# A mixture-of-experts stage: norm weights applied in the router's copies, rows scaled beside the routing, first weights split early

## The chip, the core and the metric

The program runs on one core of one Trainium2 chip. Its engines run side by side, each in its own order: TensorE (PE; PEld is its weight load), VectorE (DVE), ScalarE (ACT), GpSimd (POOL) and SyncE (SP), which here only issues DMAs. They wait for each other through semaphores, which the kernel sets and waits for by hand. The metric is the time of one execution on the device in microseconds; lower is better.

## The reference

The reference is a four-layer decoder on x (16 x 100 x 256). Each layer adds an attention, a cross attention and a feed-forward block, each on a layer norm of x. The change lies in the last block of the third layer, a small transformer with a mixture of experts of its own. Cut to what matters (S = 16, BATCH = 100, so 1600 tokens of 256):

```
hidden_after_attn = hidden_states + attn_out @ proj_weight.T
x = _ln(hidden_after_attn, ln2_weight, ln2_bias).reshape(-1, H)
probs = softmax(x @ router_weight)                 # 8 experts
top_p, top_i = top_k(probs, 2);  top_p = top_p / sum(top_p)
# each expert takes up to 500 tokens, in order of the tokens
exp_in  = padded_tokens.reshape(8, 500, H)
act     = gelu(einsum('ech,ehf->ecf', exp_in, moe_w1))       # 256 -> 1024
exp_out = einsum('ecf,efh->ech', act, moe_w2)                # 1024 -> 256
moe     = zeros.at[padded_ids].add(exp_out * padded_probs)
return hidden_after_attn + moe
```

## The kernel before, in words

The program is one core's list of stages; at the end of a stage all engines drain. The function `moe_transformer` has two stages, and only the second is changed. It holds the 1600 tokens as 16 blocks `b` of 100 rows (100 partitions x 256). Four blocks make a group `g` of 400 columns for transposed tiles. The four banks of PSUM (`bank0` to `bank3`) are handed out in turn: TensorE claims the next bank once its last reader has freed it, so the order of the claims in `tensor()` decides who waits. In each engine the order is that of the code in `sync()`, `tensor()`, `scalar()`, `vector()` and `gpsimd()`.

The second stage goes like this. SyncE loads the norm's weight and shift as a row (`ln2`), the router's weight, a table `earlier` and the index of the experts; VectorE's first instruction (L781) needs `earlier`. SyncE then clears the buffer of expert rows in DRAM with eight transfers of 500 KB (L901), and behind them loads w1 and w2 of expert 0 (L3067, L3071).

The norm (`Norm`, L192): for each group VectorE measures mean and variance, GpSimd takes the root (L252), VectorE writes the normed rows of even blocks (L245) and ScalarE those of odd ones (L259) into `normed` (`ln_rows` in the trace). Then, block by block, GpSimd multiplies by the weight (L3239), VectorE adds the shift (L3213) and, between, adds the attention's result to the residual (L3215). When a group of blocks is done, TensorE transposes it for the router (L3118, two banks of four transposes for each group); ScalarE copies the first half from its bank (L3162), VectorE the second (L3219). 64 small matmuls make the router's logits. VectorE then does the routing (L795 to L869, with one exponent on ScalarE and 16 small matmuls for the rank). GpSimd waits for the routing, for the clearing and for each block's shift, and scatters each block's rows with two indirect DMAs (L911), 32 in all, into the buffer in DRAM.

The experts come in a pipeline: in turn e, TensorE does the second matmuls of expert e - 3 (`y`, 96 matmuls), the first ones of e - 2 (`h`, 48) and the transposes of the rows of e - 1 (L3108). Rows, weights and hidden values are each split into a high and a low part of reduced width: ScalarE copies the high part (L3153 rows, L3155 w1, L3146 w2, L3143 hidden) and VectorE subtracts it for the low part (L3197, L3200, L3182, L3178). The GELU is L3139. There is one buffer of split w1 and one of split w2, and two of whole weights. SyncE loads the rows of expert 0 (L3077) once all scatters have landed:

```
if e == 0:
    sp.wait_ge(*rows.all_placed())
if e >= 2:
    sp.wait_ge(*one.full(("xT", e - 2, DC - 1)))
sp.dma_start(xin[e % 2][0:n_rows], rows.of(rows.x, e))
```

At the end GpSimd gathers each token's two results (L927) and VectorE adds them with their gates (L941), and norms for the next layer between them.

Of the kernel before, what the change touches and what calls it, by code (L numbers as in the profile page):

```python
# [18 lines left out]
P = 128  # L19
# [2853 lines left out]
def moe_transformer(k):  # L2873
# [162 lines left out]
    with k.stage() as s:  # L3036
        E, cap, HC, n_rows = L2_EXPERTS, L2_CAP, 1024 // P, L2_CAP // L2_TILES
        ln2, ln2_loaded = s.row("L2_ln2")
        normed = s.sb("ln2_rows", [P, B, D])
# [16 lines left out]
        def sync():  # L3056
            rows.sync_clear()
            for e in range(E + 3):
                if e >= 3:
                    for a in range(L2_TILES):  # L3060
                        sp.wait_ge(*one.emptied(("y", e - 3, a)))
                    sp.dma_start(rows.of(rows.y, e - 3), y[(e - 3) % 2][0:n_rows]
                                 ).then_inc(rows.stored[(e - 3) % 2].tick(), 16)
                if e < E:
                    if e >= 2:
                        sp.wait_ge(*w1_lo.at(e - 1))
                    sp.dma_start(w1[e % 2][:], k.A["L2_ffn_moe_w1"][e].rearrange("(c p) n -> p c n", p=P)  # L3067
                                 ).then_inc(w1_loaded[e % 2].tick(), 16)
                    if e >= 2:
                        sp.wait_ge(*w2_lo.at(e - 1))  # L3070
                    sp.dma_start(w2[e % 2][:], k.A["L2_ffn_moe_w2"][e].rearrange("(c p) n -> p c n", p=P)  # L3071
                                 ).then_inc(w2_loaded[e % 2].tick(), 16)
# [59 lines left out]
        def scalar():  # L3132
            def hidden(e):
                for m in range(HC):
# [9 lines left out]
                    if m == HC // 2:  # L3144
                        act.wait_ge(*w2_loaded[e % 2].at(e // 2 + 1))
                        act.activation(w2_parts[:, 0], w2[e % 2][:], ACT.Copy).then_inc(w2_hi.tick(), 1)  # L3146

            def transposed(e):
# [5 lines left out]
                act.wait_ge(*w1_loaded[e % 2].at(e // 2 + 1))  # L3154
                act.activation(w1_parts[:, 0], w1[e % 2][:], ACT.Copy).then_inc(w1_hi.tick(), 1)  # L3155
# [17 lines left out]
        def vector():  # L3173
            def hidden(e):
                for m in range(HC):
# [4 lines left out]
                    if m == HC // 2:  # L3180
                        dve.wait_ge(*w2_hi.at(e + 1))
                        dve.tensor_tensor(w2_parts[:, 1], w2[e % 2][:], w2_parts[:, 0].bitcast(F32), ALU.subtract  # L3182
                                          ).then_inc(w2_lo.tick(), 1)
# [9 lines left out]
            def transposed(e):  # L3193
                for c in range(DC):
# [4 lines left out]
                dve.wait_ge(*w1_hi.at(e + 1))  # L3199
                dve.tensor_tensor(w1_parts[:, 1], w1[e % 2][:], w1_parts[:, 0].bitcast(F32), ALU.subtract  # L3200
                                  ).then_inc(w1_lo.tick(), 1)
# [3 lines left out]
            for g in range(NG):  # L3205
                for b in range(g * GB, (g + 1) * GB):
                    norm2.vector_measure(b)
                norm2.vector_group(g)
            for b in range(B):
                if b == 0:  # L3210
                    dve.wait_ge(*ln2_loaded.at(1))
                dve.wait_ge(*scaled.at(b + 1))
                dve.tensor_tensor(normed[0:T, b, :], normed[0:T, b, :], ln2[0:T, D:2 * D], ALU.add  # L3213
                                  ).then_inc(rows_done.tick(), 1)
                dve.tensor_tensor(k.x[0:T, b, :], k.x[0:T, b, :], k.xn[0:T, b, :], ALU.add).then_inc(x_added.tick(), 1)  # L3215
            for g in range(NG):
                key = ("lnT", g, 1)
                dve.wait_ge(*one.full(key))
                dve.tensor_copy(k.xnT[:, 1, g * GC:(g + 1) * GC], one.tile(key)[:, 0:GC]).then_inc(one.free(key), 1)  # L3219
            router.vector(one)  # L3220
# [12 lines left out]
        def gpsimd():  # L3233
# [77 lines left out]
def lay_out(inp):  # L3311
# [44 lines left out]
    o["L2_ln1"] = columns(a["L2_ffn_ln1_weight"], a["L2_ffn_ln1_bias"])  # L3356
    o["L2_ln2"] = np.concatenate([a["L2_ffn_ln2_weight"], a["L2_ffn_ln2_bias"]])[None]
# [25 lines left out]
```

## Time and profile before

| what | value |
| --- | --- |
| time, median of 3 runs | 3862.76 us (3861.4 to 3869.33) |
| profiled execution, its own time | 3865.09 us |
| its span in the trace | 3863.8 us |
| TensorE matmul busy | 3050.6 us (79% of the span) |
| VectorE busy | 2049.4 us (53%) |
| ScalarE busy | 1340.1 us (35%) |
| GpSimd busy | 646.6 us (17%) |
| mean granted clock of TensorE | 0.889 |

The span runs from the first to the last instruction. Busy shares are means over twelve blocks with different limits; the stage that is changed lies from about 2527 to 2959 us, and only its own rows tell what a change in it is worth. The granted clock is given as a share of full speed; its two levels are 2.4 GHz (1.0) and 1.2 GHz (0.5). A time on the axis of the trace counts from the start of the span.

### The profile page before, as it was taken

To read this page: it belongs to the slowest core of one execution; us is meant where nothing else is said; L and a number is where in the kernel's file an instruction comes from. 1 tells how busy PE (TensorE), PEld (TensorE's weight loads), DVE (VectorE), ACT (ScalarE), POOL (GpSimd) and SP (SyncE) were. 2 spreads that over 40 slices of the span, in tenths; PEclk is the share of its full clock that TensorE was granted. 3 is DMA by queue.
4 is the path that set the end of the run, shared out by engine and by line. 5 is a ranking of instruction groups with operands and counts; after the bars stand their busy time and mean duration, and the time that the engine had idled before them with its cause. 6 is when DMAs were issued, how large, how long until landed. Compare 5 with 4: busy or idle time off the path is not lost.

```text
span 3863.8 us, 68005 instructions
## 1 busy us (share of the span) xinstructions
PE 3050.6 (79%) x27044; PEld 2409.2 (62%) x27044; DVE 2049.4 (53%) x4881; ACT 1340.1 (35%) x3077; POOL 646.6 (17%) x512
## 2 busy tenths in 40 slices
PE   6997575787999998498788886834873869999996
PEld 3665464465888887355566674634862548888884
DVE  4566502465666666722476664552434655555554
ACT  1111022223444544411344442203431225555552
POOL 2332101001232323000000000022003002223231
PEclk9998698897999999698898887956985989999998
DMA  2000274002000000000100000023311010000000
GB/s 85 1 1 24 95 242 155 17 2 68 10 14 10 14 10 24 17 22 0 29 17 13 17 6 11 2 76 98 101 51 45 2 56 9 13 9 13 9 5 26
DMA packets 94151, 136.95 MB, mean 35 GB/s; under 512 B 14898, under 2 KB 72186, under 8 KB 93712
## 3 DMA queue, kind: packets, MB, share of 16 engines
q1 hardware_dynamic: 87696, 124.65, 10.2%
q0 software_dynamic: 6144, 7.96, 0.8%
q8 instruction: 219, 3.59, 0.4%
q14 instruction: 92, 0.75, 0.1%
HBM read 116.44 MB, written 18.02 MB: 35 GB/s over the span
## 4 chain that ended last, share of the span: by engine, by line
PE 60%; issue 14%; DVE 12%; ACT 5%; POOL 4%; DMA 3%; SPq 1%; POOLq 1%; ACTq 0%; DVEq 0%
PE bank L394 40%; PE bank L1567 4%; PE scores L1541 3%; PE scores L1164 3%; PE bank L1553 2%; PE bank L1962 2%; DVE neg_max L1217 1%; PE scores L1153 1%; PE bank L1193 1%; POOL L_expert_in L911 1%; DMA expert_in<-L_expert_in 1%; POOL gathered L927 1%; DVE o L628 1%; PE scores L1930 1%; PE bank L1176 1%
## 5 line engine op out<-in xcount | busy, mean ns | idle before, releaser
L1815 POOL TENSOR_TENSOR probs<-probs,softmax_small 100x722 f32<-100x722 f32 x256 | 353.2, 1401 | 885.9 <-DVE softmax_small L1751 885.9
L394 PE MATMUL bank<-Wv_hi,context_hi_lo 128*128 128x512 f32 (+3 forms) x960 | 321.4, 382 | 44.8 <-DVE context_hi_lo L1687 35.6
L394 PE MATMUL bank<-context_hi_lo,Wk_hi 128*128 128x362 f32 x1152 | 316.5, 356 | 3.7 <-DVE probsT L2111 3.7
L252 POOL TENSOR_TENSOR rstd<-rstd,minus_half 100x4 f32<-100x4 f32 x56 | 57.8, 1033 | 1351.2 <-DVE rstd L234 1350.9
L394 PEld LDWEIGHTS bank<-context_hi_lo,Wk_hi 128*128 128x128 f32 x1152 | 200.5, 189 | 44.4 <-DVE probsT L2111 4.7
L394 PEld LDWEIGHTS bank<-Wv_hi,context_hi_lo 128*128 128x128 f32 (+1 forms) x960 | 174.2, 186 | 82.1 <-issue 51.3
L322 PE MATMUL bank<-ident,xn 100*128 100x100 f32 x384 | 57.6, 310 | 180.8 <-ACT xn L259 116.9
L1553 PE MATMUL bank<-ident,probs 100*128 100x100 f32 (+1 forms) x1536 | 172.5, 256 | 23.1 <-DVE kT L1710 12.6
L394 PE MATMUL bank<-context_hi_lo,Wk_lo 128*128 128x362 f32 x576 | 189.0, 328 | 0.0
L1553 PEld LDWEIGHTS bank<-ident,probs 100*128 100x128 f32 (+1 forms) x1536 | 157.9, 151 | 47.4 <-DVE kT L1710 16.0
L1656 ACT ACTIVATE probs<-probs,softmax_small 100x361 f32<-100x361 f32 x256 | 150.0, 589 | 101.7 <-DVE softmax_small L1740 101.7
L394 PE MATMUL bank<-Wv_lo,context_hi_lo 128*128 128x512 f32 (+3 forms) x480 | 180.9, 377 | 0.0
L1656 ACT ACTIVATE probs<-scores,softmax_small 100x361 f32<-100x361 f32 x256 | 141.3, 560 | 98.4 <-DVE softmax_small L1745 98.4
L1567 PE MATMUL bank<-probsT,values 128*64 128x100 f32 (+1 forms) x3072 | 162.0, 254 | 14.4 <-DVE probsT L1758 12.5
L322 PEld LDWEIGHTS bank<-ident,xn 100*128 100x128 f32 x384 | 47.1, 178 | 194.3 <-ACT xn L259 123.4
L1567 PEld LDWEIGHTS bank<-probsT,values 128*64 128x64 f32 (+1 forms) x3072 | 137.8, 137 | 47.4 <-issue 24.2
L1206 ACT ACTIVATE probsT<-scores 100x800 f32<-100x800 f32 (+2 forms) x90 | 79.3, 882 | 247.8 <-PE scores L1164 247.8
L259 ACT ACTIVATE xn<-x,rstd 100x256 f32<-100x256 f32 x96 | 52.4, 593 | 314.8 <-DVE rstd L241 314.8
L1217 DVE TENSOR_REDUCE neg_max<-scores 100x8 f32<-100x800 f32 (+2 forms) x90 | 94.3, 1048 | 125.4 <-PE scores L1164 124.9
L1541 PE MATMUL scores<-kT,qT 64*100 64x362 f32 x1536 | 158.5, 338 | 0.0
L2028 ACT ACTIVATE probs<-scores,neg_max 100x361 f32<-100x361 f32 x256 | 123.6, 564 | 96.7 <-DVE neg_max L2103 96.7
L1665 ACT ACTIVATE probsT<-bank 105x200 f32<-105x200 f32 x256 | 84.5, 338 | 205.9 <-PE bank L1553 205.7
(391 smaller groups left out, 7216.9 us busy)
## 6 DMA issues: line engine op xcount, KB each, us to landing
w<-in_L_ffn_W SPq DMA_DIRECT2D x32, 1024.0 KB, 6.9
contextT<-in_ctxT SPq DMA_DIRECT2D x64, 361.0 KB, 3.0
w<-in_L_ffn_moe_w SPq DMA_DIRECT2D x16, 1024.0 KB, 9.4
L_expert_in<-zero SPq DMA_DIRECT2D x8, 500.0 KB
expert_in<-L_expert_in SPq DMA_DIRECT2D x8, 500.0 KB
L_expert_out<-expert_out SPq DMA_DIRECT2D x8, 500.0 KB
L_xattn_Wq<-in_L_xattn_Wq SPq DMA_DIRECT2D x2, 1024.0 KB
L_xattn_Wo<-in_L_xattn_Wo SPq DMA_DIRECT2D x2, 1024.0 KB
```

The source lines that it names most:

```text
L322: ins = pe.transpose(bank.t[:, j * T:(j + 1) * T], k.xn[0:T, g * GB + j, c * P:(c + 1) * P], k.ident[0:T, 0:T])
L394: ins = pe.matmul(out, lhsT, rhs, start=(i == 0), stop=(i == len(pairs) - 1))
L1164: last[turned] = pe.matmul(self.scores_of(slot.t, n)[:, j, e * n:(e + 1) * n], fixed, moving, start=self.mask is None, stop=self.mask is N ...
L1206: act.activation(self.pT[step % 3][0:n, :, 0:n].rearrange("p (j e) t -> p j e t", e=2), self.scores_of(self.two.tile(("scoresT", step)), n ...
L1217: dve.tensor_reduce(self.top[step % 2][0:n, self.HD:2 * P - self.HD].rearrange("p (e x) -> p x e", e=2) [:, 0::self.STRIP, :], self.scores ...
L1541: ins = pe.matmul(slot.t[0:T, i, 0:S2 + 1], q[turn % QRING][rows, x, cols], kT[n % KRING][rows, y, :], start=(step == 0), stop=(step == 2))
L1553: ins = pe.transpose(bank.t[0:kn, (2 * j + i) * T:(2 * j + i + 1) * T], probs[n % 4][0:T, i, k0:k0 + kn], k.ident[0:T, 0:T])
L1567: ins = pe.matmul(bank.t[i * HD:(i + 1) * HD, 0:T], v[b % 2][0:kn, kc, (2 * u + i) * HD:(2 * u + i + 1) * HD], pT[n % 2][0:kn, kc, i, :], ...
L1656: ins = act.activation(p[0:T, i, :], source[:, i, :], ACT.Exp, bias=sm[0:T, 1, i:i + 1], scale=-1.0 if masked else 1.0, accum_out=sm[0:T, ...
L1665: act.activation(pT[n % 2][0:kn, KC - 1], one.tile(key)[0:kn, 0:2 * T].rearrange("p (i t) -> p i t", t=T), ACT.Copy).then_inc(one.free(key ...
L1815: pool.tensor_tensor(p, p, inv.unsqueeze(2).broadcast_to([T, 2, S2]), ALU.mult).then_inc(normalised.tick(), 1)
L2028: ins = act.activation(probs[n % 4][0:T, i, :], S[0:T, i, 0:S2], ACT.Exp, bias=top[n % 4][0:T, i:i + 1], scale=1.0)
```

## The change

Three things are changed in the second stage. The norm's weight and shift are loaded once more as columns (`ln2_columns`, 128 x 4), and the transposes for the router take the rows before weight and shift are applied; ScalarE's and VectorE's copies from the banks apply them. GpSimd's multiplies wait for the transposes of their group (they overwrite the rows), and VectorE's adds of the shift stand behind the routing. And SyncE loads the weights of experts 0 and 1 ahead of its wait for the scatters, with the split of expert 0's weights taken out of the experts' turns: on ScalarE behind the router's exponent, on VectorE behind the adds of the shift, ahead of the residual adds.

```
@@ sync()
+            def weights(e):
+                if e >= 2:
+                    sp.wait_ge(*w1_lo.at(e - 1))
+                sp.dma_start(w1[e % 2][:], k.A["L2_ffn_moe_w1"][e].rearrange("(c p) n -> p c n", p=P)
...
             rows.sync_clear()
+            for e in range(2):
+                weights(e)
+            sp.wait_ge(*rows.all_placed())
             for e in range(E + 3):
...
                 if e < E:
                     if e >= 2:
-                        sp.wait_ge(*w1_lo.at(e - 1))
...
-                    if e == 0:
-                        sp.wait_ge(*rows.all_placed())
+                        weights(e)
@@ tensor()
                     if c == 0:
-                        pe.wait_ge(*rows_done.at((g + 1) * GB))
+                        pe.wait_ge(*norm2.normed(g * GB + GB - 1))
+                        pe.wait_ge(*norm2.normed(g * GB + GB - 2))
@@ scalar()
+            act.wait_ge(*ln2_columns_loaded.at(1))
...
-                act.activation(k.xnT[:, 0, g * GC:(g + 1) * GC], one.tile(key)[:, 0:GC], ACT.Copy
-                               ).then_inc(one.free(key), 1)
+                act.activation(k.xnT[:, 0, g * GC:(g + 1) * GC], one.tile(key)[:, 0:GC], ACT.Identity,
+                               bias=ln2_columns[:, DC:DC + 1], scale=ln2_columns[:, 0:1]).then_inc(one.free(key), 1)
             router.scalar()
+            w1_whole(0)
+            w2_whole(0)
@@ vector()
+            for g in range(NG):
+                key = ("lnT", g, 1)
+                dve.wait_ge(*one.full(key))
+                dve.tensor_scalar(k.xnT[:, 1, g * GC:(g + 1) * GC], one.tile(key)[:, 0:GC], ln2_columns[:, 1:2],
+                                  ln2_columns[:, DC + 1:DC + 2], ALU.mult, ALU.add).then_inc(one.free(key), 1)
+            router.vector(one)
...
+            w1_rest(0)
+            w2_rest(0)
@@ gpsimd()
                 pool.wait_ge(*norm2.normed(b))
+                if b % GB == 0:
+                    for c in range(DC):
+                        pool.wait_ge(*one.full(("lnT", b // GB, c)))
```

`w1_whole`, `w2_whole`, `w1_rest` and `w2_rest` are the four split instructions as functions; the experts' turns call them for e >= 1.

VectorE in the second stage, from the last normed rows to the start of the routing, the kernel before with - and the change with +; L245 is the norm's last step, L3213 the shift, L3215 the residual, L3219 and L3237 the copy from a bank, L795 the start of the routing:

```order
 L245 TENSOR_SCALAR ln_rows<-xn,mv,rstd 100x256 x2
-L3213 TENSOR_TENSOR ln_rows<-ln_rows,L_ln_285 100x256
-L3215 TENSOR_TENSOR x<-x,xn 100x256
...
-L3219 COPY xnT<-bank 128x400 x4
+L3237 TENSOR_SCALAR xnT<-bank,L_ln_columns 128x400 x4
 L795 COPY logits<-bank 100x128
```

The 32 additions (16 pairs; one pair stands) are gone from ahead of the copies, which now apply weight and shift. VectorE again, in the kernel with the change, behind the last instruction of the routing (L869); L3243 is the shift, L3193 and L3198 the low parts of expert 0's w1 and w2, L3248 the residual:

```order
L869 TENSOR_TENSOR gate<-gate,keep 100x16
L3243 TENSOR_TENSOR ln_rows<-ln_rows,L_ln_285 100x256 x16
L3193 TENSOR_TENSOR w_hi_lo<-w_318,w_hi_lo 128x2048
L3198 TENSOR_TENSOR w_hi_lo<-w_320,w_hi_lo 128x2048
L3248 TENSOR_TENSOR x<-x,xn 100x256 x16
```

The additions and the two splits now stand between the routing and the first expert's rows. SyncE's DMAs from the clearing of the buffer (L901) on, the kernel before with - and the change with + (`w` are whole weights, `expert_in` the rows of an expert):

```order
 L901 DMA L_expert_in<-zero 125x4x256 x8
-L3067 DMA w_317<-in_L_ffn_moe_w 128x2x1024
-L3071 DMA w_319<-in_L_ffn_moe_w 128x8x256
-L3077 DMA expert_in_326<-L_expert_in 125x4x256
-L3067 DMA w_318<-in_L_ffn_moe_w 128x2x1024
...
+L3061 DMA w_318<-in_L_ffn_moe_w 128x2x1024
+L3065 DMA w_320<-in_L_ffn_moe_w 128x8x256
+L3061 DMA w_319<-in_L_ffn_moe_w 128x2x1024
+L3065 DMA w_321<-in_L_ffn_moe_w 128x8x256
+L3083 DMA expert_in_327<-L_expert_in 125x4x256
+L3083 DMA expert_in_328<-L_expert_in 125x4x256
```

The weights of expert 1 moved from behind the first expert's rows to ahead of them.

## Rows read from the trace of the kernel before

**Rows 1.** Chain that ended last, stretch 2520 to 2720: start, length, what (us)

```profile
2561.26 33.96 issue
...
2636.58 2.40 DMA L_expert_in<-ln_rows,put
2639.00 9.05 DMA expert_in<-L_expert_in
```

**Rows 2.** Timeline 2547 to 2600: start, length (us), engine, line, operation, [idle before <-releaser]

```profile
2548.02 13.24 POOL L3239 TENSOR_TENSOR ln_rows<-ln_rows,L_ln 100x256 f32<-100x256 f32 x16
...
2548.68 1.63 DVE L245 TENSOR_SCALAR ln_rows<-xn,mv,rstd 100x256 f32<-100x256 f32 x2
2548.80 1.09 ACT L259 ACTIVATE ln_rows<-xn,rstd 100x256 f32<-100x256 f32 x2 [3.69 <-DVE rstd L241]
...
2556.50 1.57 PE L3118 MATMUL bank<-ident,ln_rows 100*128 100x100 f32 x8 [29.26 <-DVE ln_rows L3213]
...
2570.50 10.72 PE L394 MATMUL bank<-L_ffn_router_weight,xnT 128*100 128x8 f32 x64
...
2581.26 0.29 DVE L795 COPY logits<-bank 100x128 f32<-100x128 f32 x1 [9.94 <-PE bank L394]
...
2596.11 1.23 POOL L911 DMA_INDIRECT L_expert_in<-ln_rows,put  x1 [34.86 <-issue]
```

**Rows 3.** Timeline: issue of a load, VectorE's first instruction, issue of the last clearing

```profile
2528.54 0.40 SPq L182 DMA_DIRECT2D earlier<-in_earlier  x1
...
2531.10 0.21 DVE L781 CAST earlier_bf<-earlier 100x100 bf16<-100x100 f32 x1 [3.40 <-DMA earlier<-in_earlier]
...
2558.37 4.52 SPq L901 DMA_DIRECT2D L_expert_in<-zero  x1
```

**Rows 4.** Groups by shape: copies of 128x400 (busy us, mean ns | idle)

```profile
L2682 ACT ACTIVATE queries_by_parity<-bank,queries_bias,scaled_parity 128x400 f32<-128x400 f32 x16 | 10.1, 681 | 31.6 <-PE bank L394 31.6
...
L2983 ACT ACTIVATE ln1T<-bank,L_ln 128x400 f32<-128x400 f32 x8 | 6.6, 1000 | 0.0
...
L3162 ACT ACTIVATE xnT<-bank 128x400 f32<-128x400 f32 x4 | 2.0, 504 | 18.7 <-PE bank L3118 18.7
...
L3002 DVE TENSOR_SCALAR keys_by_parity<-bank,head_parity,max_row 128x400 f32<-128x400 f32 x16 | 10.3, 686 | 13.7 <-PE bank L394 13.7
```

**Rows 5.** The tile ln_rows: its shift on VectorE, min/median/max ns

```profile
L3213 DVE TENSOR_TENSOR ln_rows<-ln_rows,L_ln x16: 409/410/944, 2550.2 to 2567.2; 100x256 f32<-100x256 f32 x16
```

**Rows 6.** Windows: length; busy PE, PEld, DVE, ACT, POOL; PEclk, DMA share, GB/s

```profile
2574.00:2578.00 4.00, 4.00 (x26) 4.00 (x25) 0.00 (x0) 0.00 (x0) 0.00 (x0) 0.50 0.16 52
...
2888.00:3863.80 975.80, 800.14 (x7360) 639.61 (x7360) 506.59 (x1146) 393.59 (x1024) 232.32 (x184) 0.91 0.06 19
```

**Rows 7.** Timeline 2649 to 2673: the first expert

```profile
2649.98 1.44 DVE L3197 TENSOR_TENSOR expert_inT<-bank,expert_inT 128x500 fp32r<-128x500 f32 x2 [54.85 <-ACT expert_inT L3153]
...
2652.54 2.29 DVE L3200 TENSOR_TENSOR w_hi_lo<-w,w_hi_lo 128x2048 fp32r<-128x2048 f32 x1 [1.12 <-ACT w_hi_lo L3155]
...
2654.93 13.10 PE L394 MATMUL bank<-expert_inT,w_hi_lo 128*128 128x500 f32 x48 [4.85 <-DVE w_hi_lo L3200]
...
2662.65 0.59 ACT L3139 ACTIVATE h_whole<-bank 128x500 f32<-128x500 f32 x1
...
2664.01 0.59 ACT L3139 ACTIVATE h_whole<-bank 128x500 f32<-128x500 f32 x1
...
2670.06 0.59 ACT L3139 ACTIVATE h_whole<-bank 128x500 f32<-128x500 f32 x1 [0.75 <-DVE hT L3178]
...
2672.16 13.16 PE L394 MATMUL bank<-w_hi_lo,hT 128*125 128x256 f32 x96 [3.27 <-DVE hT L3178]
```

**Rows 8.** The gather L927, min/median/max ns of 48, and one L941 beside it

```profile
L927 POOL DMA_INDIRECT gathered<-L_expert_out,get x48: 1062/1074/1190, 644.3 to 2948.4; - x48
...
2897.67 0.48 DVE L941 SCALAR_TENSOR_TENSOR x<-gathered,gate,x 100x256 f32<-100x256 f32 x1 [0.16 <-DMA gathered<-L_expert_out,get]
```

**Rows 9.** Line L3071, loads of w2: from issue to landing, min/median/max

```profile
DMA to landing us min/median/max: 5.2/5.4/13.2
```

More of the change, by code:

```diff
@@ L3038, in moe_transformer @@
         ln2, ln2_loaded = s.row("L2_ln2")
+        ln2_columns, ln2_columns_loaded = s.plain("L2_ln2_columns")
         normed = s.sb("ln2_rows", [P, B, D])
@@ L3056, in sync @@
         def sync():
+            def weights(e):
+                if e >= 2:
+                    sp.wait_ge(*w1_lo.at(e - 1))
+                sp.dma_start(w1[e % 2][:], k.A["L2_ffn_moe_w1"][e].rearrange("(c p) n -> p c n", p=P)
+                             ).then_inc(w1_loaded[e % 2].tick(), 16)
+                if e >= 2:
+                    sp.wait_ge(*w2_lo.at(e - 1))
+                sp.dma_start(w2[e % 2][:], k.A["L2_ffn_moe_w2"][e].rearrange("(c p) n -> p c n", p=P)
+                             ).then_inc(w2_loaded[e % 2].tick(), 16)
             rows.sync_clear()
+            for e in range(2):
+                weights(e)
+            sp.wait_ge(*rows.all_placed())
             for e in range(E + 3):
@@ L3065, in sync @@
                     if e >= 2:
-                        sp.wait_ge(*w1_lo.at(e - 1))
[L3067 to L3072, printed above, removed]
-                    if e == 0:
-                        sp.wait_ge(*rows.all_placed())
+                        weights(e)
                     if e >= 2:
@@ L3132, in scalar, with w1_whole, w2_whole @@
         def scalar():
+            def w1_whole(e):
+                act.wait_ge(*w1_loaded[e % 2].at(e // 2 + 1))
+                act.activation(w1_parts[:, 0], w1[e % 2][:], ACT.Copy).then_inc(w1_hi.tick(), 1)
+            def w2_whole(e):
+                act.wait_ge(*w2_loaded[e % 2].at(e // 2 + 1))
+                act.activation(w2_parts[:, 0], w2[e % 2][:], ACT.Copy).then_inc(w2_hi.tick(), 1)
             def hidden(e):
@@ L3143, in hidden @@
                     act.activation(hT[:, 0, m, :], h[turn % 2][:], ACT.Copy).then_inc(h_hi.tick(), 1)
-                    if m == HC // 2:
-                        act.wait_ge(*w2_loaded[e % 2].at(e // 2 + 1))
-                        act.activation(w2_parts[:, 0], w2[e % 2][:], ACT.Copy).then_inc(w2_hi.tick(), 1)
+                    if m == HC // 2 and e >= 1:
+                        w2_whole(e)
             def transposed(e):
@@ L3173, in vector, with w1_rest, w2_rest @@
         def vector():
+            def w1_rest(e):
+                dve.wait_ge(*w1_hi.at(e + 1))
+                dve.tensor_tensor(w1_parts[:, 1], w1[e % 2][:], w1_parts[:, 0].bitcast(F32), ALU.subtract
+                                  ).then_inc(w1_lo.tick(), 1)
+            def w2_rest(e):
+                dve.wait_ge(*w2_hi.at(e + 1))
+                dve.tensor_tensor(w2_parts[:, 1], w2[e % 2][:], w2_parts[:, 0].bitcast(F32), ALU.subtract
+                                  ).then_inc(w2_lo.tick(), 1)
             def hidden(e):
@@ L3179, in hidden @@
                                       ).then_inc(h_lo.tick(), 1)
[L3180 to L3183, printed above, removed]
+                    if m == HC // 2 and e >= 1:
+                        w2_rest(e)
             def expert_out(e):
@@ L3198, in transposed @@
                                       ALU.subtract).then_inc(one.free(key), 1)
-                dve.wait_ge(*w1_hi.at(e + 1))
-                dve.tensor_tensor(w1_parts[:, 1], w1[e % 2][:], w1_parts[:, 0].bitcast(F32), ALU.subtract
-                                  ).then_inc(w1_lo.tick(), 1)
+                if e >= 1:
+                    w1_rest(e)
             router.vector_tables()
@@ L3208, in vector @@
                 norm2.vector_group(g)
+            dve.wait_ge(*ln2_columns_loaded.at(1))
+            for g in range(NG):
[4 more added lines that the diff above has]
+            router.vector(one)
+            dve.wait_ge(*ln2_loaded.at(1))
             for b in range(B):
-                if b == 0:
-                    dve.wait_ge(*ln2_loaded.at(1))
                 dve.wait_ge(*scaled.at(b + 1))
@@ L3214, in vector @@
                                   ).then_inc(rows_done.tick(), 1)
+            w1_rest(0)
+            w2_rest(0)
+            for b in range(B):
                 dve.tensor_tensor(k.x[0:T, b, :], k.x[0:T, b, :], k.xn[0:T, b, :], ALU.add).then_inc(x_added.tick(), 1)
[L3216 to L3220, printed above, removed]
             for e in range(E + 3):
@@ L3356, in lay_out @@
     o["L2_ln1"] = columns(a["L2_ffn_ln1_weight"], a["L2_ffn_ln1_bias"])
+    o["L2_ln2_columns"] = columns(a["L2_ffn_ln2_weight"], a["L2_ffn_ln2_bias"])
     o["L2_ln2"] = np.concatenate([a["L2_ffn_ln2_weight"], a["L2_ffn_ln2_bias"]])[None]
```

4 lines of the change are left out of this document (2 added, 2 removed).

## The prediction

> **What bounds the kernel now.** I read the granted clock first (one core, so no die to compare), then the chain that ended last, then the timeline of the one stage that the edit touches, then the waits in it, and last single groups by shape. The chain is mostly TensorE over the whole program, but between 2527 and 2655 us it is not [rows 1]: the reader is to see one long serial line there. The last norm group, the multiplies on GpSimd, a piece of 33.96 us that the chain calls issue, the 32 scatters, a DMA of 2.40 us, a DMA of 9.05 us, transposes, the split of the first expert's w1, and only then the experts' matmuls. The timeline opens the 33.96 us [rows 2]: GpSimd ends its multiplies at 2561.26, VectorE adds the shift behind them (L3213), transposes follow (L3118), the router's 64 matmuls start at 2570.50 and take 10.72 us, VectorE's routing starts at 2581.26 and the first scatter at 2596.11. So each thing that this change takes from between the norm and the scatter counts in full until something else is late.
>
> **Stage start.** One more load (128x4) is issued ahead of that of `earlier`. An issue of that kind takes 0.40 us [rows 3], 0.44 with its gap, and VectorE's first instruction waits for `earlier` [rows 3], so the whole stage begins 0.4 us later. Bounds: 0, if landing and not issue decides, and 0.9, if the queue also carries 128 rows of 16 bytes slowly. I take 0.4.
>
> **Transposes and copies.** The transposes no longer wait for multiply and add; they wait for the norm alone. Groups 0 and 1 fill the four banks while VectorE and ScalarE still norm groups 2 and 3, so they are hidden. Groups 2 and 3 need banks back, and ScalarE copies only after its last norm instruction, which ends at 2549.89 (2548.80 + 1.09 [rows 2]), 2550.3 with the shift of 0.4. VectorE's last ends at 2550.31, 2550.7 with the shift. ScalarE's copy now scales and shifts. No row shows just that form; below it is the plain copy at 0.504 us, above it the ln1 copy at 1.000 (also with weight and shift, but it writes permuted columns), and between them L2682, Identity with bias and scale from a bank of the same size, at 0.681 [rows 4]. I take 0.68, nearest in form. VectorE's copies: 0.686 with two scalars from a bank [rows 4], and 0.94 if GpSimd's multiplies beside them bring them to what an add takes there [rows 5]; I take 0.69; either frees the banks in time. Two of each lie ahead of the banks of groups 2 and 3, side by side on two engines. TensorE then does two times eight transposes at 1.57 us each [rows 2]. So: 2550.3 + 0.7 + 3.15 = 2554.2, and the router's matmuls start there. VectorE frees bank 1 at 2551.4 (2550.7 + 0.69; 2551.7 with 0.94), before TensorE reaches it at 2551.8. The bounds of the copies move the start by 0.2 earlier and 0.5 later.
>
> **Router and routing.** 64 matmuls at 10.72 us [rows 2], with the granted clock at 0.50 [rows 6], the lower level of 1.2 GHz; I leave it there. VectorE's routing starts at 2564.9 instead of 2581.26: 16.4 us earlier. GpSimd's multiplies wait for the transposes of their group, which for groups 0 and 1 are long done; so they run from 2548.4 to 2562 as before, clear of the routing. From the routing's start to the first scatter are 14.85 us [rows 2], which stay. GpSimd also waits for the clearing of the buffer. Its last piece is issued at 2558.37 [rows 3], and behind it the first w1 and w2; from 2574 to 2578 all of them together move but 52 GB/s, 0.2 MB [rows 6]. So the clearing has landed before 2578 and is not what is late next. The second pair of weights, 2 MB more at 5.4 us each [rows 9], ends by 2589, beside the first scatters.
>
> **Adds behind the routing.** The scatter now needs the shift added to row block 0, which VectorE does after routing: 0.41 us [rows 5] and a handover, 0.45. So it starts at 2564.9 + 14.85 + 0.45. Later adds are hidden: one 0.41 us add per block against two scatters, 2.6 us. That is 2580.2 instead of 2596.11: **15.9 us** gained to here. Left beside the scatter, as cover, are the 15 other adds, two weight splits of 2.29 us [rows 7] and the 16 residual adds (L3215). Without that cover they would cost 17.7 us (32 x 0.41 + 4.6).
>
> **Does VectorE hold the scatters?** Before, VectorE is idle through the 32 scatters; now it runs operations with two operands in SBUF for some 15 us. The add took 0.41 alone and 0.94 beside GpSimd's multiply [rows 5], so the two engines do hold each other somewhere. The nearest row for an indirect DMA is the gather L927: between its instructions VectorE runs L941, 0.48 us, also with two operands in SBUF, and most of the 48 gathers lie beside one; still their shortest is 1.06, their median 1.07 and their longest 1.19 [rows 8]. I take 0. The other bound is all 17.7 us.
> The Trainium skill (SBUF — State Buffer, section "Who interferes with whom") says that a VectorE instruction with two SBUF inputs contends with a GpSimd instruction that reads SBUF, and that the later one blocks in full; a scatter takes its row numbers from SBUF. By that rule the sum would be smaller, by up to the cover named above; by the gather rows it is not. This is the first rival.
>
> **Scatter and first expert rows.** The 32 scatters (2596.11 to 2636.58) and the 2.40 us to land [rows 1] stay. The first transfer of expert rows took 9.05 us [rows 1], with w1(1) and w2(1) right behind it. Now rows(1) is right behind it and then w1(2) and w2(2), whose waits are long met: the same four sizes in another order. Bounds: 0 gained, or 2.1, if rows(0) goes at the pace of the clearing, which issued 500 KB in 4.52 us [rows 3], and lands with the 2.4 us of a scatter. I take 1.0: it shares for less of its time.
>
> **Splits off the path.** TensorE's first expert matmul waited until 2654.93 for the split of w1, idle for 4.85 us [rows 7]. Now it waits for VectorE's second half of the transposed rows, which ended at 2651.42 (2649.98 + 1.44 [rows 7]): **3.4 us**. In the first expert the w2 split sat between ScalarE's fifth and sixth GELU. Their pitch is 1.36 us (2662.65 to 2664.01 [rows 7]); without the split the eighth starts at 2664.01 + 3 x 1.36 = 2668.1, when its bank is just full (2654.93 + 13.10), and the w2 matmuls, which wait for what ScalarE and VectorE do to it, start a GELU, a copy and a subtract later. Those ran 2.1 us behind the start of the GELU in the trace (2670.06 for the eighth's GELU, 2672.16 for the matmuls, [rows 7]), so at 2670.2: **2.0 us**. The other seven experts keep their order, and nothing behind the stage changes: 0.
>
> **Sum.** 15.9 + 1.0 + 3.4 + 2.0 = 22.3 us. The profiled execution took 3865.09, which gives 3842.8; it is 2.3 above the median of the three runs, 3862.76, so for a median I say **3840.5**. A difference under 0.2%, 7.7 us, can't be told from none.
>
> **Rivals.**
> *The scatters are held (8%).* All 17.7 us of VectorE work delay them: 4.6 us gained, 3858.2, no difference. For it: the 0.94 beside 0.41. Against it: the gather rows.
> *The multiplies slide into the routing (7%).* If GpSimd's 16 multiplies began only after the transposes of groups 2 and 3, VectorE's routing would pay 0.53 (0.94 - 0.41) for each: 8.5 us, 3849.0. Against it: only multiplies 8 to 15 wait for those groups, and in the order they come at 2555, after the transposes. The change would then do only half of what it does.
> *The clock gives it back (3%), slower than before.* All that follows runs 22 us earlier against a clock that changes level: the stages after 2888 take 975.8 us at a mean of 0.91 [rows 6]. Work on the bound at half the clock loses half its time, so 44.6 us more at the lower level there cancel the gain (mean 0.887); beyond that the kernel is slower, some 3866 at 0.884 (51 us more, 25.5 lost). Against it: runs of the kernel before spread by only 8 us.
> *The first expert rows come late (6%).* A w2 load has taken 13.2 us to land once, of 5.4 in the median [rows 9]; if rows(0) does, instead of 8.05, the gain is 17.1: 3845.7.
>
> **How the numbers follow.** The forecast has 76%: 3840.5, in itself from 3839 (copies 0.2, load 0.4, rows 1.1) to 3843 (copies 0.5, load 0.5, rows 1.0, handover 0.5). The range 3834 to 3850 adds, below, the 4 us that half the spread of the runs makes, and above the late rows and the sliding multiplies; held scatters and the clock, 11%, and some of the rest stay out. Faster: 76 + 7 + 6 = 89%; same 8%; slower 3%.
>
> **What the new profile would show.** Transposes of group 0 near 2537 and of group 2 near 2551; the router's matmuls from 2554.2; ScalarE's copies near 0.68; the first scatter at 2580.2 with a pitch of 1.30 from the first to the last; rows(0) in about 8 us; the first expert matmuls 3.3 us after the first transposes begin, without a split between; 1.3 us of idle TensorE ahead of the first w2 matmuls, where 3.27 were [rows 7]. I am wrong if the scatters' pitch grows while VectorE adds, if the multiplies lie beside the routing, if the router's matmuls still wait for VectorE, or if the gain at the gather is there and gone by the end.

## The result and the profile after

| | median of the runs | beside the kernel before | ratio, 95% interval |
| --- | --- | --- | --- |
| changed kernel | 3845.97 us (3842.24 to 3855.05, 6 runs) | 3868.11 us | 0.9954 [0.9941, 0.9967] |
| again, first set of experiments | 3844.27 us (3841.0 to 3845.72, 5 runs) | 3864.4 us | 0.9945 [0.9931, 0.9959] |
| again, last set | 3845.87 us (3839.72 to 3856.73, 6 runs) | 3865.45 us | 0.9956 [0.9941, 0.9971] |

By these ratios the change makes the kernel faster by 0.44 to 0.55%, 17 to 21 us; the medians themselves lie 19.6 to 22.1 us apart. I had forecast 3840.5 of 3862.76, a ratio of 0.9942 and 22.3 us: the median lies 5.5 us above the forecast, inside its range. The first profiled execution took 3855.05 us, the longest of its six, and shows why. Its chain through the stage (start, length, what) answers to [rows 1]:

```profile
2553.89 2.93 PE bank L3125 x16
2556.82 10.53 PE bank L394 x64
...
2589.48 7.89 issue
...
2637.60 6.70 DMA expert_in<-L_expert_in
```

The piece of 33.96 us is gone, but a new piece named issue stands among the scatters, 7.89 us long. The timeline opens it, as it did in [rows 2] (start, length, engine, line, operation, idle before):

```profile
2551.39 11.06 POOL L3270 TENSOR_TENSOR ln_rows<-ln_rows,L_ln 100x256 f32<-100x256 f32 x16
...
2553.89 2.93 PE L3125 MATMUL bank<-ident,ln_rows 100*128 100x100 f32 x16 [8.01 <-ACT xnT L3177]
2554.85 0.68 ACT L3177 ACTIVATE xnT<-bank,L_ln_columns 128x400 f32<-128x400 f32 x1 [0.45 <-PE bank L3125]
2555.52 0.69 DVE L3237 TENSOR_SCALAR xnT<-bank,L_ln_columns 128x400 f32<-128x400 f32 x1 [0.63 <-PE bank L3125]
...
2556.61 10.72 PE L394 MATMUL bank<-L_ffn_router_weight,xnT 128*100 128x8 f32 x64
...
2567.36 0.29 DVE L795 COPY logits<-bank 100x128 f32<-100x128 f32 x1 [9.82 <-PE bank L394]
...
2581.26 5.46 DVE L3243 TENSOR_TENSOR ln_rows<-ln_rows,L_ln 100x256 f32<-100x256 f32 x16
...
2582.71 1.41 POOL L911 DMA_INDIRECT L_expert_in<-ln_rows,put  x1 [20.25 <-DVE ln_rows L3243]
2584.42 12.93 POOL L911 DMA_INDIRECT L_expert_in<-ln_rows,put  x1 [0.30 <-DVE ln_rows L3243]
2586.63 2.28 DVE L3193 TENSOR_TENSOR w_hi_lo<-w,w_hi_lo 128x2048 fp32r<-128x2048 f32 x1
2588.83 2.28 DVE L3198 TENSOR_TENSOR w_hi_lo<-w,w_hi_lo 128x2048 fp32r<-128x2048 f32 x1
2591.03 5.44 DVE L3248 TENSOR_TENSOR x<-x,xn 100x256 f32<-100x256 f32 x16
2597.66 1.00 POOL L911 DMA_INDIRECT L_expert_in<-ln_rows,put  x1 [0.30 <-issue]
```

The front part stands as forecast: copies of 0.68 and 0.69, transposes, router, routing. Then the second of 32 scatters takes 12.93 us, through VectorE's remaining adds, both splits and all residual adds. VectorE's last add ends at 2591.03 + 5.44 = 2596.47, the scatter at 2597.35, 0.88 later; the rest have their pitch of 1.30 again. At the first expert (as [rows 7], its first and second matmuls):

```profile
2647.82 12.99 PE L394 MATMUL bank<-expert_inT,w_hi_lo 128*128 128x500 f32 x48 [1.48 <-DVE expert_inT L3222]
...
2662.94 11.60 PE L394 MATMUL bank<-w_hi_lo,hT 128*125 128x256 f32 x96 [1.28 <-DVE hT L3205]
```

TensorE waits 1.48 us for the rows alone (4.85 before, for the split) and 1.28 ahead of the second matmuls (3.27 before). Those take 11.60 us instead of 13.16. The windows over them (columns as [rows 6]), first in the kernel before, then in the changed one, show the clock:

```profile
2672.16:2685.32 13.16, 13.16 (x97) 13.16 (x98) 4.59 (x6) 1.90 (x2) 0.00 (x0) 0.87 0.28 97
```

```profile
2662.94:2674.54 11.60, 11.60 (x97) 11.60 (x98) 4.50 (x6) 1.90 (x2) 0.00 (x0) 1.00 0.01 1
```

Before, behind the longer idle time, the granted clock was 0.87 on the mean, part of the stretch at the lower level of 1.2 GHz; now it is 1.00, 2.4 GHz throughout. The DMA traffic beside it has gone too, 97 GB/s before and 1 now.

The stage as a sum, each step as us gained against the kernel before. All times of a profile are counted from the end of VectorE's last instruction in the stage before it, since the unchanged stages ahead end anywhere from 2522.2 to 2530.6 us in the profiles (the last three columns are runs of the next section; the number in brackets is the step's length before):

| step | forecast | first profile | e1_change | e7_change_again | e2_clear |
| --- | --- | --- | --- | --- | --- |
| first scatter earlier | 15.9 | 16.3 | 16.5 | 16.4 | 17.2 |
| first to last scatter (40.5 before) | 0 | -12.0 | -4.3 | -4.3 | 0.0 |
| last scatter to first transposes (11.6) | 1.0 | 2.4 | 2.3 | 2.3 | 2.3 |
| transposes to first matmuls (6.75) | 3.4 | 3.4 | 3.4 | 3.4 | 3.4 |
| first to second matmuls (17.2) | 2.0 | 2.1 | 1.6 | 1.7 | 2.5 |
| second matmuls to first gather (219.7) | 0 | 1.4 | 1.6 | 1.6 | 1.8 |
| sum | 22.3 | 13.5 | 21.0 | 21.1 | 27.1 |

### The profile page after: what moved, and what is told of

It is laid out like the page before. It is cut to its first block, busy times and chain, and to the rows that moved or that the text cites. A ratio compares the mean times of both kernels' runs of the same rounds, so it can differ in the third digit from the quotient of the medians.

```text
span 3853.7 us, 68012 instructions
## 1 busy us (share of the span) xinstructions
PE 3049.5 (79%) x27044; PEld 2410.5 (63%) x27044; DVE 2042.2 (53%) x4881; ACT 1339.5 (35%) x3077; POOL 655.9 (17%) x512
## 4 chain that ended last, share of the span: by engine, by line
PE 61%; issue 13%; DVE 12%; ACT 5%; POOL 4%; DMA 3%; SPq 1%; POOLq 1%; ACTq 0%; DVEq 0%
PE bank L394 41%; PE bank L1567 4%; PE scores L1541 3%; PE scores L1164 3%; PE bank L1553 2%; PE bank L1962 2%; PE scores L1153 1%; DVE neg_max L1217 1%; PE bank L1193 1%; POOL L_expert_in L911 1%; DMA expert_in<-L_expert_in 1%; PE scores L1930 1%; DVE o L628 1%; POOL gathered L927 1%; PE bank L1176 1%
## 5 line engine op out<-in xcount | busy, mean ns | idle before, releaser
L1553 PEld LDWEIGHTS bank<-ident,probs 100*128 100x128 f32 (+1 forms) x1536 | 158.0, 151 | 47.3 <-DVE kT L1710 15.9
```

The lines of the kernel that those rows point to most:

```text
L1553: ins = pe.transpose(bank.t[0:kn, (2 * j + i) * T:(2 * j + i + 1) * T], probs[n % 4][0:T, i, k0:k0 + kn], k.ident[0:T, 0:T])
```

## The experiments

Theory H: operations of VectorE with two inputs in SBUF, back to back, hold a scatter on GpSimd. Rival W: the weights of two experts, loaded beside the scatters, hold them. Rival A: ScalarE's two splits, which also stand there now, do. Only H says that it goes when VectorE alone is moved away.

**The changed kernel again, and VectorE cleared.** In the second kernel the weights stay early and ScalarE's splits stay beside the scatters; only VectorE's work is moved:

```
+            for b in range(B): <wait for the multiply of b; add of the shift to b>
             router.vector(one)
-            for b in range(B): <the same>
+            dve.wait_ge(*rows.all_placed())
             w1_rest(0)
             w2_rest(0)
-            for b in range(B): <residual add of b>
     in expert_out(e):
+                for b in range(2 * e, 2 * e + 2): <residual add of b>
```

> The changed kernel itself, timed in more rounds. Its stage gained 13.9 us in its profile (from the norm's first root to the gather's first), while the stages ahead of it wandered by 3 to 5 us in both directions without any edit in them. Theory H (VectorE holds the scatters, 12 us of the forecast gain lost, the rest kept): a ratio near 0.9964, some 14 us. Rival C (the clock or something else outside the stage adds or takes several us): the ratio differs from 0.9964 by more than 0.001. The profile should again show one scatter of about 13 us.

> VectorE is kept off the scatters: the shift is added ahead of the routing (VectorE is idle there for 9.8 us while the router's matmuls run), expert 0's weights are split on VectorE only once all scatters have landed, and the residual is added two blocks per expert behind its outputs. Theory H (operations of VectorE with two operands in SBUF hold the scatters): all 32 scatters at a pitch of 1.30 us, 40.5 us from first to last instead of 52.5; the adds are hidden, so the first scatter starts 0.5 us earlier; the splits (4.6 us) fit into the 8 us until the first transposed rows; 12.5 us faster than the changed kernel, ratio to the kernel before 0.993. Rival W (the 2 MB of weights that are still landing when the scatters start hold the second one): the long scatter stays at 10 to 13 us, and the time stays at that of the changed kernel. Rival A (ScalarE's two splits, which run beside the first scatters, hold them): a hold of about 4 us stays.

e1_change: ratio 0.9945 where H had expected 0.9964, and in its profile not the hold of 13 us again but another one in another place: 4.76 us, beside the splits. The residual adds held none for more than 1.04. e2_clear: 3836.88 us (3834.99 to 3842.55), ratio 0.9931 [0.9917, 0.9944]. One line sums up its 32 scatters (minimum, median, maximum in ns); the other shows the adds, ahead of the routing and beside GpSimd's multiplies:

```profile
L911 POOL DMA_INDIRECT L_expert_in<-ln_rows,put x32: 987/991/1228, 2579.1 to 2619.5; - x32
```

```profile
2554.32 9.25 DVE L3244 TENSOR_TENSOR ln_rows<-ln_rows,L_ln 100x256 f32<-100x256 f32 x16
...
2564.22 0.29 DVE L795 COPY logits<-bank 100x128 f32<-100x128 f32 x1 [0.65 <-PE bank L394]
```

No scatter is held. W and A fall: the weights' loads still land until 6.1 us behind the start of the first scatter (5.3 in the first profile of the changed kernel), and ScalarE's split of w2 runs beside the first two. The adds cost nothing ahead of the routing, as they end 0.65 us before the router's matmuls do.

**Residual adds moved, splits moved.** Each undoes one part of what VectorE has beside the scatters: e3 puts the residual adds into the experts' turns, e4 puts the splits of expert 0 back there on both engines.

```
e3:  in expert_out(e):  + for b in range(2 * e, 2 * e + 2): <residual add of b>
     in vector():       - for b in range(B): <residual add of b>
e4:  in hidden, transposed:  - if ... and e >= 1   (w1, w2 of expert 0 split in turn)
     scalar(): - w1_whole(0); w2_whole(0)     vector(): - w1_rest(0); w2_rest(0)
```

> Only the 16 residual adds (5.4 us) are moved, two per expert behind its outputs; the shift and the two splits stay beside the scatters. Theory H: the long scatter ends when VectorE's splits end, so it is 5.4 us shorter: about 7.5 us instead of 12.9. Rivals W and A: it stays at 12.9.

> Only expert 0's splits go back into its turns, as in the kernel before; its weights are still loaded early, and the adds of the shift and of the residual stay beside the scatters. Theory H: the long scatter is 4.4 us shorter, about 8.5 us; the first expert matmuls wait for the split again, 3.4 us, and the second ones 2.1 us. Rival W: the long scatter stays at 12.9. Rival A: no long scatter at all.

One scatter was held in each. In e3 (3839.34 us) it took 4.77 us, from the first split to 0.87 us behind the second; H had expected 7.5, from an earlier start. In e4 (3847.59 us) it was the second scatter, for 8.53 us as H had it (W had 12.9, and A none, as ScalarE has no split there):

```profile
2572.96 5.45 DVE L3239 TENSOR_TENSOR ln_rows<-ln_rows,L_ln 100x256 f32<-100x256 f32 x16
2574.41 1.42 POOL L911 DMA_INDIRECT L_expert_in<-ln_rows,put  x1 [20.25 <-DVE ln_rows L3239]
2576.12 8.53 POOL L911 DMA_INDIRECT L_expert_in<-ln_rows,put  x1 [0.30 <-DVE ln_rows L3239]
2578.33 5.45 DVE L3242 TENSOR_TENSOR x<-x,xn 100x256 f32<-100x256 f32 x16
```

The residual adds end at 2583.78, the scatter at 2584.65, 0.87 later. And in e4 the first expert's matmuls wait for their split again, 6.75 us behind the transposes as before.

**Which operations hold.** The changed kernel with the adds ahead of the routing and five bursts of VectorE work placed beside the scatters, in two orders:

```
+  dve.wait_ge(*paced.at(1));   w1_rest(0); w2_rest(0)
+  dve.wait_ge(*paced.at(10));  2 x tensor_reduce(max) of 100x2048, one input
+  dve.wait_ge(*paced.at(19));  16 residual adds, back to back
+  dve.wait_ge(*paced.at(28));  11 adds of 100x256, each behind a wait for the one before
+  dve.wait_ge(*paced.at(37));  4 x tensor_copy of 100x1024, one input, in pairs
```

> The changed kernel with the adds of the shift ahead of the routing, so that VectorE is free beside the 32 scatters, and then five bursts of VectorE work placed beside them, some 6 us apart, clocked by a row of ScalarE copies into a scratch tile: (1) the two real splits of 128x2048, back to back, two inputs in SBUF, 2 x 2.28 us; (2) two maxima over 100x2048, one input, back to back; (3) the 16 real residual adds back to back, two inputs, 5.4 us; (4) 11 adds of the same size, each waiting for the one before; (5) four plain copies of 100x1024, one input, in pairs. Theory H (two SBUF inputs, back to back, hold the scatter until VectorE pauses): a scatter of some 4.6 us beside (1); 1.0 to 1.4 beside (2); up to 5.4 beside (3); under 1.5 beside (4); under 1.5 beside (5) if copies of one input don't hold. Rival B (any busy VectorE holds, whatever its inputs): (2) and (5) hold for the length of their pieces too. Rival G (a hold wants long instructions, of 2 us and more): only (1) and (2) hold, (3) doesn't. The time itself says nothing, the extra work is left over beside the scatters.

> The same five bursts in the reversed order: copies, spaced adds, residual adds, maxima, splits. If the kind of work decides, each kind holds or not as in the other order. If the place decides (the first burst behind the routing holds, whatever it is), the copies hold here and the splits don't.

The timeline of p1_probe, its long scatters and the start of four of the five bursts:

```profile
2578.15 2.29 DVE L3197 TENSOR_TENSOR w_hi_lo<-w,w_hi_lo 128x2048 fp32r<-128x2048 f32 x1 [3.96 <-ACT pace L3185]
2579.30 2.01 POOL L911 DMA_INDIRECT L_expert_in<-ln_rows,put  x1 [0.30 <-issue]
2580.36 2.29 DVE L3202 TENSOR_TENSOR w_hi_lo<-w,w_hi_lo 128x2048 fp32r<-128x2048 f32 x1
2581.61 1.89 POOL L911 DMA_INDIRECT L_expert_in<-ln_rows,put  x1 [0.30 <-issue]
...
2584.01 4.48 DVE L3258 TENSOR_REDUCE probe<-xn 100x1 f32<-100x2048 f32 x2 [1.37 <-ACT pace L3185]
2585.10 0.99 POOL L911 DMA_INDIRECT L_expert_in<-ln_rows,put  x1 [0.30 <-issue]
...
2589.97 5.45 DVE L3262 TENSOR_TENSOR x<-x,xn 100x256 f32<-100x256 f32 x16 [1.48 <-ACT pace L3185]
...
2601.92 2.67 DVE L3271 COPY probe<-xn 100x1024 f32<-100x1024 f32 x4 [0.91 <-ACT pace L3185]
2602.19 1.28 POOL L911 DMA_INDIRECT L_expert_in<-ln_rows,put  x1 [0.31 <-issue]
```

Beside the maxima a scatter takes 0.99 us, as with an idle VectorE; beside the copies at most 1.28, beside the spaced adds at most 1.08. So not any busy VectorE holds (rival B falls), nor any long operation (rival G falls). The copies are not shown to be free: the two scatters of p1 and the two of p2 that began while a copy ran took 1.04 to 1.28 us and ended 0.85 or 0.86 us behind the end of that copy, and a copy lasts but 0.7 us. So one input alone is not what lets a scatter through. The reversed order, p2_probe_reversed, gave the same by kind: 1.95 and 1.90 beside the splits, now last, 0.99 beside the maxima, at most 1.22 beside the copies. H missed in two places: the splits let one scatter out behind the first of them and another behind the second, and the 16 residual adds held none here for more than 1.18.

**The two halves of the change apart.** e5 has the front part alone (transposes of bare rows, adds behind the routing), e6 the weights and splits alone:

```
e5:  sync(), splits as before; in tensor(): pe.wait_ge(*norm2.normed(...)), copies with ln2_columns,
     vector(): adds of the shift behind router.vector(one)
e6:  sync(): + for e in range(2): weights(e)      scalar(): + w1_whole(0); w2_whole(0)
     vector(), behind the routing: + w1_rest(0); w2_rest(0)       norm and router as before
```

> Only the first half of the change: transposes of rows without weight and shift, and the adds behind the routing; the weights are loaded and split where they were. Theory H: the routing starts 16.8 us earlier, a scatter is held by what is left of 16 adds and 16 residual adds when it comes (at most 10.5 us, 8.5 in the run with the splits put back), nothing is gained at the first expert; 6 to 12 us gained in all, ratio 0.997 to 0.9985. Rival W (the second pair of weights delays the scatters): they were moved back behind the scatters here, so all scatters are 1.3 us and 16 us are gained, ratio 0.9958.

> Only the second half: weights of experts 0 and 1 loaded ahead of the wait for the scatters and expert 0's split ahead of its rows; norm and router as before. Gains by the profile of the changed kernel: 2.4 (rows of expert 0) + 3.4 (w1) + 2.1 (w2) + 1.5 (matmuls of w2). Theory H: the two splits hold a scatter for some 4.5 us only if they run beside the scatters; the residual adds here are ahead of the routing. So 5 us gained in all, ratio 0.9987; 9.4 us, ratio 0.9976, if nothing is held, which is what I forecast (6.4).

e5: 3851.15 us (3838.17 to 3856.09, 10 runs) beside 3860.61, ratio 0.9971 [0.9953, 0.9989]. e6: 3855.07 us (3846.76 to 3860.94, 10 runs), ratio 0.9977 [0.9962, 0.9992]. The scatters of the one and of the other:

```profile
L911 POOL DMA_INDIRECT L_expert_in<-ln_rows,put x32: 987/990/1415, 2573.9 to 2614.9; - x32
```

```profile
L911 POOL DMA_INDIRECT L_expert_in<-ln_rows,put x32: 988/992/2437, 2592.7 to 2635.1; - x32
```

In e5's profile none was held, although VectorE ran 32 adds beside them, and the stage gained 16.9 us to the gather. That alone W would explain too; but in e2 the weights are early and none was held either, and in e4 the same 32 adds held one. Its ten times lie in two heaps, four from 3838.2 to 3844.2 and six from 3849.6 to 3856.1, which is what a hold of some 9 us in about half of the executions would make; that is argued from the times, only one of them has a profile, and the kernel before spreads from 3851.7 to 3880.0 us on that chip. In e6 the first scatter took 2.44 us and the second 1.67, 1.9 more in all, and the stage gained 7.4 us, between the 5 of a full hold and the 9.4 of none.

**What ends a hold.** In e2's kernel, with extra adds beside the scatters whose results are left unused:

```
p3:  + for i in range(6):  dve.wait_ge(*step.now());  16 adds of 100x256
p4:  + for i in range(7):  dve.wait_ge(*step.now());  2 adds of 100x2048
```

> The version with VectorE clear of the scatters, and in it six bursts of 16 extra adds of 100x256 (two inputs in SBUF, results into a scratch tile, nothing of the output changed), back to back, with a wait for their end between bursts: some 33 us beside the scatters. Theory H as I held it (a scatter is held until VectorE pauses): one or two scatters a burst, up to 27 us longer. Theory L (a scatter comes through 0.87 us behind the end of some VectorE instruction, at each end with a chance, so a hold has no fixed length): most at 1.04 us, one or two held for a few us, in no fixed place.

> The same, with seven pairs of long adds of 100x2048 (two inputs in SBUF, 2.2 us each) in place of the bursts. Theory H: each scatter that meets a pair is held to its end, 4.7 us. Theory L: a scatter comes through 0.87 us behind the end of the first or the second of a pair, so 1.9 to 2.4 or some 4.7 us, mixed; never in the middle of one. Either way 12 to 25 us longer in all.

First p3, then p4:

```profile
2572.51 32.91 DVE L3252 TENSOR_TENSOR probe<-xn,ln_rows 100x256 bf16<-100x256 f32 x96
2573.46 1.24 POOL L911 DMA_INDIRECT L_expert_in<-ln_rows,put  x1 [18.47 <-issue]
2575.01 3.83 POOL L911 DMA_INDIRECT L_expert_in<-ln_rows,put  x1 [0.30 <-issue]
2579.14 1.16 POOL L911 DMA_INDIRECT L_expert_in<-ln_rows,put  x1 [0.30 <-issue]
```

```profile
2573.56 31.67 DVE L3253 TENSOR_TENSOR probe<-xn,ln_rows 100x2048 bf16<-100x2048 f32 x14
2574.51 2.44 POOL L911 DMA_INDIRECT L_expert_in<-ln_rows,put  x1 [18.48 <-issue]
2577.25 1.68 POOL L911 DMA_INDIRECT L_expert_in<-ln_rows,put  x1 [0.30 <-issue]
2579.23 2.01 POOL L911 DMA_INDIRECT L_expert_in<-ln_rows,put  x1 [0.30 <-issue]
2581.55 1.90 POOL L911 DMA_INDIRECT L_expert_in<-ln_rows,put  x1 [0.31 <-issue]
```

p4: 14 scatters beside 14 long adds, one for each, all held (2.44, 1.68, then 2.0 and 1.9 in turn), 53.94 us from first to last instead of 40.44. None was held through both adds of a pair, so H as I held it (until VectorE pauses) falls for long operations. p3: one scatter was held, until 0.87 us behind the end of the first burst (2572.51 + 32.91 / 6 = 2578.0, 2578.84), through some nine adds; later ones took 1.03 to 1.17. Those did not pass free: each ended 0.86 or 0.87 us behind the end of the one add that ran when it began.

This can be counted over all eleven profiles that have two-input work of VectorE beside the scatters. 87 scatters began while such an operation ran, with 0.1 us or more of it left. 79 ended 0.86 to 0.88 us behind the end of that operation (1.10 where it was the first of the 32), three behind the end of the next one, and three only 8 to 24 operations later; two, beside adds that had started 0.02 us earlier, took 0.99 like a free one. So the second theory, L, is right that a scatter comes through some 0.87 us behind the end of an operation and that a hold has no fixed length. It is wrong in that the chance is not the same at each end: mostly it is the first, and the three scatters held for long by short adds came out at their pause or at the end of all of them.

**Once more, both on one chip.**

> The changed kernel once more, on the same chip as the next run. Theory L: the hold is another number than 12.9 and 4.8 us in its profile; the ratio is 0.9945 within 0.0015 again. Theory H as a fixed rule for this code: 12.9 or 4.8 again.

> The version with VectorE clear of the scatters once more (adds of the shift ahead of the routing, split of expert 0 on VectorE behind the scatters, residual adds in the experts' turns). Both theories: all scatters 1.30 us apart, 40.5 us from first to last; 4 to 8 us faster than the changed kernel on the same chip.

The changed kernel has 0.9956 and in its profile the hold of e1 again:

```profile
2575.59 5.46 DVE L3243 TENSOR_TENSOR ln_rows<-ln_rows,L_ln 100x256 f32<-100x256 f32 x16
2577.04 1.42 POOL L911 DMA_INDIRECT L_expert_in<-ln_rows,put  x1 [20.27 <-DVE ln_rows L3243]
2578.75 1.16 POOL L911 DMA_INDIRECT L_expert_in<-ln_rows,put  x1 [0.30 <-DVE ln_rows L3243]
...
2580.96 2.29 DVE L3193 TENSOR_TENSOR w_hi_lo<-w,w_hi_lo 128x2048 fp32r<-128x2048 f32 x1
2581.55 4.76 POOL L911 DMA_INDIRECT L_expert_in<-ln_rows,put  x1 [0.30 <-issue]
2583.16 2.29 DVE L3198 TENSOR_TENSOR w_hi_lo<-w,w_hi_lo 128x2048 fp32r<-128x2048 f32 x1
```

Here L had expected a third number. The second scatter is the fork: it begins 3.16 us behind the first add here (2578.75 - 2575.59) and in the first profile (2584.42 - 2581.26), and takes 1.16 us here and 12.93 there. The same offset, to 0.01 us, stands in e1, e3 and e5, where it got through, and in e4, where it was held. In e1, e3 and e7 the scatter that then meets the first split, some 0.6 us behind its start, waits for both; those of p1, p2 and e6, 0.95 us or more behind the start of theirs, came out after one. The clear version has 3839.03 us (3833.66 to 3844.51), ratio 0.9932 [0.9919, 0.9946], and 40.42 us of scatters: 6.8 us faster than the changed kernel on that chip, 7.4 in the first set (0.998 of it in both). It is the fastest version found.

## Why the prediction was right, and where it was wrong

**Stage start, transposes and copies, router and routing: right.** In the first profile the first instruction is 0.46 us later (0.4 forecast; 0.31 and 0.36 in the other two, and as little as 0.05 in other kernels with the same load), the routing starts 16.8 us earlier (16.4), ScalarE's copies take 0.68, and the multiplies stay clear of the routing. **Adds behind the routing: right** as to the start, 16.3 of 15.9, wrong in "Later adds are hidden".

**"Does VectorE hold the scatters? ... I take 0": this step failed.** The runs put 4.3 us there in two profiles of the changed kernel and 12.0 in one, inside the bound of 17.7 that I kept. (The bound was too wide: 0.41 us is the duration of one add, but back to back they start 0.34 us apart, and the whole queue took 15.2 us.) I gave it 8% as a rival, all or nothing; in the profiles some of it happened each time.

The reason was a row read by its median. 29 of the 48 gathers [rows 8] do lie beside an L941, but in 25 of them it started only after the gather had. Four gathers began while one ran, and only two of these with more than 0.04 us of it left. They took 1.19 and 1.13 us, and the 1.19 that I put down as still short is a hold (the kernel before):

```profile
2932.31 0.47 DVE L941 SCALAR_TENSOR_TENSOR x<-gathered,gate,x 100x256 f32<-100x256 f32 x1
2932.55 1.19 POOL L927 DMA_INDIRECT gathered<-L_expert_out,get  x1 [0.30 <-issue]
```

This gather ends at 2933.74, 0.95 us behind the end of the L941, the other 0.96. A gather of 1.13 stands beside an idle VectorE too, so two would prove little; but 24 gathers in the fourteen profiles began with 0.17 us or more of an L941 left, and all 24 ended 0.94 to 0.96 us behind the end of the L941. The gathers thus waited as the scatters do, for an operation of 0.48 us that seldom ran when they began. The change lines up 34 operations without a pause, two of them of 2.28 us, so that nearly every scatter beside them meets one. The 0.94 of an add beside a multiply [rows 5], which I set aside, pointed the right way.

The Trainium skill (SBUF — State Buffer, section "Who interferes with whom") says that a VectorE instruction with two SBUF inputs contends with a GpSimd instruction that reads SBUF. The Trainium skill (the same page, section "Summary: rules for kernel authors") says that the second one to issue then blocks until the first finishes. I had put the gather's rows above it. p4 agrees with it: each scatter came out 0.86 or 0.87 us behind the end of the add that it met, the first of the 32 1.10. A wait over many instructions, the 12.93 of the first profile, is more than that rule by itself would give.

**Scatter and first expert rows: too small.** 1.0 forecast, 2.4 measured, above my own upper bound of 2.1: the transfer took 6.70 us and not 8.05. From the last scatter to the transposes are 9.2 to 9.4 us in the changed kernel, e4 and e6, where the weights are early, and 11.0 in e5 and 11.6 before, where they stand behind the rows; so it is their place in the queue. **Splits off the path: right**, 3.4 for w1 and 1.6 to 2.1 for the step with w2 (2.0). From the end of the first matmuls to the start of the second are 2.13 or 2.14 us in the three profiles and 4.13 before, so the split gave 2.0 each time; the rest of that step is the granted clock during the first matmuls, 12.98 us at 0.84 in the first profile, 13.49 at 0.81 in e1_change and 13.10 at 0.83 before.

**Nothing forecast, 1.4 to 1.6 gained:** the second matmuls of the first expert stay at 2.4 GHz. In all fourteen profiles this goes with the wait ahead of them: 3.26 to 3.28 us before, in e4 and in e5, where they take 13.13 to 13.16 us at 0.87; 1.28 in the other eleven, where they take 11.60 to 11.63 at 1.00. The DMA traffic beside them differs in the same runs, 94 to 97 GB/s in those three and 1 in the others, so that the wait is the cause is argued, not shown.

That the total of 21 us in two of three profiles, and the 22.1 us between the medians in the first row of the first table, are near 22.3 is luck: a loss of 4.3 that I denied stands beside some 3 us of gains that I left out. Where the loss was 12.0, the sum is 13.5. Of the rivals, the multiplies didn't slide, the clock gave nothing back over the program (mean 0.889 before; 0.890 to 0.892 in the profiles after), and the rows of expert 0 did not come late.

**Open:** why a scatter mostly waits for one operation and sometimes for many, as the second one does at one and the same offset of 3.16 us; no run moved that offset alone. And how often: it was held in two of the six profiles, of four kernels, that share the offset, too few for a share.

## What to carry to other kernels

Idle time of VectorE beside indirect DMAs of GpSimd is no free cover: two-input operations back to back there can hold the DMA's instruction until they end. Put them beside matmuls instead; here the 16 adds were free under the router's, and moving them, the splits and the residual adds away from the scatters gave some 7 us more. And when an unseen cost is bounded by the nearest row, ask whether that row has the same density of work, not only the same operation, and look at what stood beside its longest case.

## What the runs showed of the hardware

- A scatter on GpSimd takes 0.99 us beside an idle VectorE (1.23 the first of the 32). Of 87 that began with 0.1 us or more left of a two-input operation of VectorE, 85 ended 0.86 to 0.88 us (the first 1.10) behind the end of such an operation: 79 behind the one that they met (14 of 14 in p4), three behind the next (4.76 to 4.77 us through two splits in e1, e3 and e7).
- The other three stayed out over many adds, until they paused or ended: 3.83, 8.53 and 12.93 us. The same code at the same offset let the scatter through in 1.16 us and held it for 12.93.
- A gather that began with 0.17 us or more left of such an operation of 0.48 us ended 0.94 to 0.96 us behind its end (24 of 24; 1.07 us is its median duration, 1.19 the longest of the kernel before).
- One input: six scatters that began beside maxima took 0.99 us. Four that began beside copies of 100x1024 took 1.04 to 1.28 and ended 0.85 or 0.86 us behind the end of the copy.
- Behind a wait of TensorE of 1.28 us the next 96 matmuls ran at a granted clock of 1.00 (eleven profiles), behind one of 3.26 to 3.28 us at 0.87 (three): 11.60 and 13.16 us.
